# A feed-forward and attention block on eight cores: the up weights and their cast moved ahead of the second chunk's input and statistics

## The chip, the cores and the metric

The kernel runs on one Trainium2 chip, on all eight of its cores. Each core takes one sequence of the batch and works alone: nothing is exchanged. The metric is the device time in microseconds of the slowest core. A core has five engines with an instruction stream each: TensorE (PE, its weight loads PEld), VectorE (DVE), ScalarE (ACT), GpSimd (POOL) and SyncE (SP), which issues the transfers. They wait for each other through semaphores.

## What is computed

For x of 8 sequences, 512 tokens and 128 features each, in float32:

```
x = x + 0.5 * ffn(layernorm(x))
x = x + attention(layernorm(x))      # 16 heads of 64, causal, own layernorm with gamma and beta
x = x + 0.5 * ffn(layernorm(x))

ffn(x):  gate = x @ (w_gate/127).T ; up = x @ (w_up/127).T     # both 384 x 128, int32 values
         return (silu(gate) * up) @ (w_down/127).T             # w_down 128 x 384
```

## The kernel before

The program is written out by hand: each engine's order is the order of its code, and there is no scheduler. The 512 tokens of a core are two chunks of 256 (`CT`), each of two tiles of 128. The change lies in the first feed-forward block, at the start of the program.

**SyncE** issues the loads without waiting, one behind the other: x of chunk 0 (128 KB), the gate weights (`load_ffn(0)`, 192 KB), x of chunk 1, the up weights (`load_ffn(1)`), the down weights (`load_ffn(2)`), and then gamma and beta and the attention's weights.

**A chunk's way through the block** is this. VectorE computes the statistics (`norm(i)`: `stats` L431, `moments` L437, `variances` L442). GpSimd raises the variance to the power -0.5 (`factors(i)`, L235). VectorE normalises (`normed(i)`, L452, into `xn`). TensorE transposes (`ffn_input(m)`, L611). ScalarE copies the result as `xT_hi` (`input_hi(m)`, L303) and VectorE computes the rest, `xT_lo` (`input_lo(m)`, L466), since the products are made in two parts. TensorE multiplies the gate and up weights with xT_hi (`gate_up_hi`, L634) and with xT_lo (`gate_up_lo`, L642), for three blocks j of 128 hidden units. ScalarE applies silu (`silu(m, j)`, L308), VectorE multiplies by the up half (`hidden(m, j)`, L461), TensorE multiplies with the down weights (`down(m, j)`, L653), and VectorE adds the result to x (`ffn_add(m)`, L471).

**The weights** come as int32 and are cast: the gate weights by ScalarE (L316), the up weights by VectorE (L480), the down weights by GpSimd (L251). GpSimd's cast stands in its program behind `pool.wait_ge(normed_ready, 2)`, so it starts when both chunks are normalised.

**TensorE's order** at the start: 11 warm-up matmuls on zeros (L616), `ffn_input(0)`, 2 warm-up matmuls, `gate_up_hi(0, ...)` for gate and then for up, `gate_up_lo(0, ...)`, `ffn_input(1)`, `down(0, 0)`, `down(0, 1)`, `gate_up_hi(1, ...)`, `down(0, 2)`, `gate_up_lo(1, ...)`. So the transposes of chunk 1 stand ahead of the first down product of chunk 0. The first down product waits for the cast down weights and for `hidden(0, 0)`:

```
if m == 0 and j == 0:
    pe.wait_ge(down_weights_ready, 1)
pe.wait_ge(hidden_ready, HJ * m + j + 1)
```

VectorE's order up to the first `ffn_add` is shown with the change.

Of the kernel before, what the change touches and what calls it, by code (L numbers as in the profile page):

```python
# [20 lines left out]
HID = 384  # L21
# [15 lines left out]
def build_program(nc):  # L37
# [10 lines left out]
    with ctx:  # L48
        def sb(name, shape, dt=FP32):
            return ctx.enter_context(nc.sbuf_tensor(name, shape, dt))  # L50

        def sem(name):
            return ctx.enter_context(nc.semaphore(name))
# [16 lines left out]
        wffn_i = sb("wffn_i", [P, WJ * P], I32)  # L70
        wffn = sb("wffn", [P, 2 * HID], FP32R)
# [76 lines left out]
        ffn_loaded = [sem("ld_ffn0"), sem("ld_ffn1"), sem("ld_ffn2")]  # L148
# [3 lines left out]
        gate_weights_ready, up_weights_ready, down_weights_ready = sem("gate_weights_ready"), sem("up_weights_ready"), sem("down_weights_ready")  # L152
# [17 lines left out]
        def chunk(t, c):  # L170
            return t[:, c * CT:(c + 1) * CT]


        def chunk_of(m):
            return (0, 1, 1, 0)[m]
# [4 lines left out]
        def group_cols(i):  # L180
            return slice(GROUPS[i][0] * 2 * P, GROUPS[i][1] * 2 * P)
# [4 lines left out]
        def value_cols(g):  # L186
            return slice(g * SEQ, (g + 1) * SEQ)
# [3 lines left out]
        @block.sync  # L191
        def _(sp):
            def load_x(c):
                sp.dma_start(chunk(xres, c), chunk(x_d, c)).then_inc(x_loaded[c], 16)

            def load_ffn(i):
                cols = slice(i * HID, (i + 1) * HID)
                sp.dma_start(wffn_i[:, cols], wffn_d[:, cols]).then_inc(ffn_loaded[i], 16)

            def load_qk(i):  # L200
                sp.dma_start(wqk[:, group_cols(i)], wqk_d[:, group_cols(i)]).then_inc(qk_loaded[i], 16)

            def load_v(g):
                sp.dma_start(wv[:, value_cols(g)], wv_d[:, value_cols(g)]).then_inc(v_loaded[g], 16)

            load_x(0)
            load_ffn(0)
            load_x(1)
            load_ffn(1)
            load_ffn(2)  # L210
            sp.dma_start(vec[:, :], vec_d).then_inc(vectors_loaded, 16)
            load_qk(0)
            load_v(0)
            for i in range(1, len(GROUPS)):
                load_qk(i)
            sp.dma_start(bout[:, :], bout_d).then_inc(bias_loaded, 16)
            load_v(1)
            sp.dma_start(wo[:, :, :].rearrange("p n d -> p (n d)"), wo_d).then_inc(o_loaded, 16)
            for m in (CHUNKS, CHUNKS + 1):
                sp.wait_ge(ffn_added, m + 1)  # L220
                sp.dma_start(chunk(out_d, chunk_of(m)), chunk(xres, chunk_of(m))).then_inc(stored, 16)
            sp.wait_ge(stored, 16 * CHUNKS)
# [199 lines left out]
        def _(dve):  # L422

            def normed_tile(i, t):

                c = norm_chunk(i)
                return (b_sum[c] if i >= 2 * CHUNKS else chunk(xres, c))[:, t * P:(t + 1) * P]
# [16 lines left out]
            def norm(i, eps):  # L444
                stats(i)
                moments(i)
                variances(i, eps)

            def normed(i):
                dve.wait_ge(factors_ready, i + 1)  # L450
                for t in range(TC):
                    last = dve.tensor_scalar(xn[:, i, t * P:(t + 1) * P], normed_tile(i, t),  # L452
                                             bnmv[:, i, t, 0:1], rstd[:, i, t:t + 1], ALU.subtract, ALU.mult)
                last.then_inc(normed_ready, 1)
# [3 lines left out]
            def hidden(m, j):  # L458
                f, i = m // CHUNKS, chunk_of(m) * HJ + j
                dve.wait_ge(silu_ready, HJ * m + j + 1)  # L460
                dve.tensor_tensor(h_f[:, i, :], h_f[:, i, :], b_gu[f][i][:, CT:], ALU.mult).then_inc(hidden_ready, 1)  # L461

            def input_lo(m):
                f, c = m // CHUNKS, chunk_of(m)
                dve.wait_ge(xT_hi_ready, m + 1)
                dve.tensor_tensor(xT_lo[:, c, :], b_in[f][c], xT_hi[:, c, :].bitcast(FP32), ALU.subtract).then_inc(xT_lo_ready, 1)  # L466
# [7 lines left out]
            dve.wait_ge(x_loaded[0], 16)  # L474
            norm(0, FFN_EPS)
            normed(0)
            dve.wait_ge(x_loaded[1], 16)
            norm(1, FFN_EPS)
            dve.wait_ge(ffn_loaded[1], 16)
            dve.tensor_copy(wffn[:, HID:2 * HID], wffn_i[:, HID:2 * HID]).then_inc(up_weights_ready, 1)  # L480
            input_lo(0)
            normed(1)
            hidden(0, 0)
            hidden(0, 1)
            input_lo(1)
            hidden(0, 2)
# [406 lines left out]
```

## Time and profile before

| | us |
|---|---|
| median of 3 runs | 113.29 (113.27, 113.29, 114.36) |
| profiled execution | 114.32 |
| its span, slowest core (7) | 112.5 |
| spans of the eight cores | 111.0 to 112.5 |
| TensorE busy | 101.8 (90% of the span) |
| VectorE busy | 75.1 (67%) |
| ScalarE busy | 70.5 (63%) |
| GpSimd busy | 48.7 (43%) |
| DMA, share of the 16 engines' span | 10.5% on SyncE's queue |

The span is from the first to the last instruction of a core; the time of the execution has something around it. Busy shares are averages over the whole program. The block of the change is its first tenth, and what counts there is read from the timeline: each row of it has the start in us from the span's start, the duration, engine, line and operation, what is written and what is read, and, in brackets, how long the engine was idle before it and what ended that.

### The profile page before, as it was taken

The page shows a single profiled execution, that of the slowest core. Times are in us where ns is not written, and L with a number is a line of the kernel's source. Part 1 is how long each engine was busy: PE and PEld are TensorE (multiplying, and loading weights), DVE is VectorE, ACT ScalarE, POOL GpSimd, SP SyncE. Part 2 cuts the span into 40 slices and gives each one's busy share as a digit, 9 for nine tenths or more (in the row PEclk, how much of TensorE's full clock was granted, in tenths as well). Part 3 has the DMA queues.
Part 4 walks back from the last instruction along what each step waited for, and adds up shares of the span by engine and source line. Part 5 has one row for each costly group of instructions (what it writes and reads, how often), then busy time and mean ns, then how long its engine had stood idle before and what let it go on. Part 6 is the DMA issues. An engine that isn't in the chain of part 4 may idle for free.

```text
span 112.5 us, 2686 instructions; the slowest of 8 cores (111.0 to 112.5 us)
## 1 busy us (share of the span) xinstructions
PE 101.8 (90%) x1000; PEld 73.1 (65%) x1000; DVE 75.1 (67%) x261; ACT 70.5 (63%) x204; POOL 48.7 (43%) x91
## 2 busy tenths in 40 slices
PE   5947879997799999999999999999999999997890
PEld 2326865543668677786867878688688677665690
DVE  0628467877687599569759957967977964443651
ACT  5114273759969469666956966696696596355330
POOL 4225622354987831920792292076067058012000
PEclk9999999999999999999999999999999999999999
DMA  2879910000000000000000000000000000000002
GB/s 70 187 229 229 315 66 0 3 6 0 3 0 3 6 0 0 0 6 0 0 6 0 0 0 0 9 0 0 6 0 0 9 0 0 0 6 0 0 0 93
DMA packets 2317, 3.52 MB, mean 31 GB/s; under 512 B 384, under 2 KB 1408, under 8 KB 2304
## 3 DMA queue, kind: packets, MB, share of 16 engines
q1 hardware_dynamic: 2304, 3.34, 10.5%
q8 instruction: 8, 0.13, 0.4%
q14 instruction: 5, 0.04, 0.1%
HBM read 3.08 MB, written 0.26 MB: 30 GB/s over the span
## 4 chain that ended last, share of the span: by engine, by line
PE 66%; ACT 11%; DVE 9%; DMA 6%; POOL 2%; issue 2%; SPq 1%; DVEq 0%
PE bank L710 14%; PE bank L761 13%; PE bank L721 8%; DMA wffn_i<-w_ffn 6%; PE bank L782 5%; PE bank L653 5%; ACT prob L347 5%; PE bank L605 5%; DVE bank L514 4%; PE bank L688 3%; PE bank L607 3%; PE bank L606 3%; PE bank L634 2%; POOL prob L274 2%; PE bank L685 2%
## 5 line engine op out<-in xcount | busy, mean ns | idle before, releaser
L274 POOL TENSOR_SCALAR prob<-prob,rrec 128x128 f32<-128x128 f32 (+2 forms) x64 | 32.7, 532 | 34.6 <-DVE rrec L520 34.6
L347 ACT ACTIVATE prob<-bank,negm 128x128 f32<-128x128 f32 (+2 forms) x64 | 32.9, 531 | 8.8 <-DVE negm L514 8.8
L514 DVE CUSTOM_DVE_ANT_0 bank<-bank,mask 128x128 f32<-128x128 f32 (+2 forms) x64 | 29.3, 520 | 2.4 <-PE bank L710 2.1
L710 PE MATMUL bank<-k,q 64*128 64x128 f32 (+3 forms) x128 | 19.7, 443 | 0.5 <-ACT pt L354 0.5
L761 PE MATMUL bank<-pt,v 128*64 128x128 f32 (+1 forms) x288 | 19.4, 287 | 0.5 <-DVE pt L525 0.5
L761 PEld LDWEIGHTS bank<-pt,v 128*64 128x64 f32 x288 | 16.2, 137 | 5.6 <-issue 3.6
L710 PEld LDWEIGHTS bank<-k,q 64*128 64x128 f32 x128 | 11.0, 186 | 6.1 <-issue 3.7
L525 DVE COPY pt<-bank 128x384 f32<-128x384 f32 (+1 forms) x24 | 13.3, 596 | 2.2 <-PE bank L721 2.0
L354 ACT ACTIVATE pt<-bank 128x384 f32<-128x384 f32 (+1 forms) x24 | 11.8, 526 | 4.4 <-PE bank L721 4.2
L721 PEld LDWEIGHTS bank<-ident,prob 64*128 64x128 f32 x320 | 11.1, 139 | 4.3 <-POOL prob L274 4.1
L347 ACT ACTIVATION_READ_ACCUMULATOR prob<-bank,negm 128x1 f32 x64 | 13.4, 209 | 0.0
L721 PE MATMUL bank<-ident,prob 64*128 64x64 f32 x320 | 12.9, 227 | 0.4 <-POOL prob L274 0.3
L235 POOL TENSOR_TENSOR rstd<-vareps,minus_half 128x2 f32<-128x2 f32 x6 | 4.2, 697 | 15.4 <-DVE vareps L442 15.4
L782 PE MATMUL bank<-wo,o 128*128 128x128 f32 x64 | 9.3, 288 | 0.0
L308 ACT ACTIVATE h_f<-bank 128x256 f32<-128x256 f32 x12 | 4.1, 382 | 8.3 <-PE bank L642 8.2
L782 PEld LDWEIGHTS bank<-wo,o 128*128 128x128 f32 x64 | 7.9, 191 | 1.9 <-ACT o L363 1.2
L514 DVE DVE_READ_ACCUMULATOR2_ANT negm<- 128x1 f32 x64 | 9.0, 140 | 0.0
L653 PE MATMUL bank<-wdown,h_f 128*128 128x128 f32 x48 | 7.0, 286 | 1.5 <-DVE h_f L461 1.5
L616 PE MATMUL bank<-zero_bf 128*128 128x512 bf16 x18 | 6.4, 495 | 1.3 <-POOL zero_bf L227 1.3
L653 PEld LDWEIGHTS bank<-wdown,h_f 128*128 128x128 f32 x48 | 5.9, 191 | 2.6 <-DVE h_f L461 1.8
L359 ACT ACTIVATE q<-bank 128x512 f32<-128x512 f32 x6 | 3.6, 598 | 5.5 <-PE bank L607 5.5
L530 DVE COPY k<-bank 128x512 f32<-128x512 f32 x6 | 4.2, 692 | 4.2 <-PE bank L607 4.2
(73 smaller groups left out, 127.5 us busy)
## 6 DMA issues: line engine op xcount, KB each, us to landing
wqk<-w_qk SPq DMA_DIRECT2D x4, 256.0 KB, 7.1
wffn_i<-w_ffn SPq DMA_DIRECT2D x3, 192.0 KB, 6.3
wv<-w_v SPq DMA_DIRECT2D x2, 256.0 KB, 7.2
wo<-w_o SPq DMA_DIRECT2D x1, 512.0 KB, 8.6
xres<-x SPq DMA_DIRECT2D x2, 128.0 KB, 2.9
out<-xres SPq DMA_DIRECT2D x2, 128.0 KB, 1.7
bout<-b_out SPq DMA_DIRECT2D x1, 128.0 KB, 8.3
vec<-vectors SPq DMA_DIRECT2D x1, 1.0 KB, 6.1
```

The costliest lines, as they stand in the source:

```text
L274: last = pool.tensor_scalar(cols, cols, stat(rrec, s, i, h), 1.0, ALU.mult, ALU.mult)
L347: last = act.activation(prob[h][:, s % SLOTS, cols], b_s[s % SLOTS][h][:, cols], ACT.Exp, bias=stat(negm, s, i, h), scale=-1.0, accum_out= ...
L354: act.activation(pt[:, s % SLOTS, 0:blocks, 0:DH], b_s[s % SLOTS][0][:, 0:blocks * DH].rearrange("p (b q) -> p b q", q=DH), ACT.Copy).then ...
L514: last = dve.tensor_tensor_reduce(tile, tile, mask[:, SEQ - P * (q + 1):], scale=-1.0, scalar=-MASKED, op0=ALU.add, op1=ALU.min, accum_out ...
L525: dve.tensor_copy(pt[:, s % SLOTS, 0:blocks, DH:], b_s[s % SLOTS][1][:, 0:blocks * DH].rearrange("p (b q) -> p b q", q=DH)).then_inc(pt_re ...
L605: pe.matmul(dst, lhs[0], rhs[1], start=start, stop=False)
L616: pe.matmul(into[:, :], zero_bf[:, 0:P], zero_bf[:, :], start=True, stop=True)
L653: last = pe.matmul(b_down[f][c][:, t * P:(t + 1) * P], h_f[:, i, t * P:(t + 1) * P], wdown[:, j * P:(j + 1) * P], start=(j, t) == (0, 0), ...
L710: last = pe.matmul(b_s[s % SLOTS][h][:, block_cols(s, i)], q_sb[n % 2][half(h), q * P:(q + 1) * P], k_sb[n % 2][half(h), 0:(q + 1) * P], s ...
L721: last = pe.transpose(b_s[s % SLOTS][part][:, at:at + DH], prob[h][rows, s % SLOTS, b * P:(b + 1) * P], ident[rows, rows])
L761: last = pe.matmul(into[half(h), dst], v_sb[:, g, kt, head * DH:(head + 1) * DH], turned.rearrange("p b q -> p (b q)"), start=start and kt ...
L782: last = pe.matmul(into[:, t * P:(t + 1) * P], o_sb[n % 2][:, q * P:(q + 1) * P], wo[:, n, :], start=start and t == 0, stop=stop and t == ...
```

## The change

SyncE issues the up weights' load ahead of x of chunk 1. VectorE's `input_lo(0)` and its cast of the up weights move ahead of the wait for x of chunk 1 and that chunk's statistics, and `hidden(0, 0)` moves ahead of `normed(1)`.

```diff
             load_x(0)
             load_ffn(0)
+            load_ffn(1)
             load_x(1)
-            load_ffn(1)
             load_ffn(2)
...
             dve.wait_ge(x_loaded[0], 16)
             norm(0, FFN_EPS)
             normed(0)
+            input_lo(0)
+            dve.wait_ge(ffn_loaded[1], 16)
+            dve.tensor_copy(wffn[:, HID:2 * HID], wffn_i[:, HID:2 * HID]).then_inc(up_weights_ready, 1)
             dve.wait_ge(x_loaded[1], 16)
             norm(1, FFN_EPS)
-            dve.wait_ge(ffn_loaded[1], 16)
-            dve.tensor_copy(wffn[:, HID:2 * HID], wffn_i[:, HID:2 * HID]).then_inc(up_weights_ready, 1)
-            input_lo(0)
+            hidden(0, 0)
             normed(1)
-            hidden(0, 0)
             hidden(0, 1)
             input_lo(1)
             hidden(0, 2)
```

On VectorE, before, from the first chunk's `normed` (xn) to the first `ffn_add` (xres), "x2" being one instruction for each of the two tiles or blocks:

```order
L452 TENSOR_SCALAR xn<-xres,bnmv,rstd 128x128 x2
L431 BN_STATS bnst<-xres 128x6 x2
L437 BN_AGGR bnmv<-bnst 128x2 x2
L442 TENSOR_SCALAR vareps<-bnmv 128x2
L480 CAST wffn<-wffn_i 128x384
L466 TENSOR_TENSOR xT_lo<-bank,xT_hi 128x256
L452 TENSOR_SCALAR xn<-xres,bnmv,rstd 128x128 x2
L461 TENSOR_TENSOR h_f<-h_f,bank 128x256 x2
L466 TENSOR_TENSOR xT_lo<-bank,xT_hi 128x256
L461 TENSOR_TENSOR h_f<-h_f,bank 128x256
L471 SCALAR_TENSOR_TENSOR xres<-bank,xres 128x256
```

The same piece of VectorE's order with the change:

```order
L452 TENSOR_SCALAR xn<-xres,bnmv,rstd 128x128 x2
L466 TENSOR_TENSOR xT_lo<-bank,xT_hi 128x256
L479 CAST wffn<-wffn_i 128x384
L431 BN_STATS bnst<-xres 128x6 x2
L437 BN_AGGR bnmv<-bnst 128x2 x2
L442 TENSOR_SCALAR vareps<-bnmv 128x2
L461 TENSOR_TENSOR h_f<-h_f,bank 128x256
L452 TENSOR_SCALAR xn<-xres,bnmv,rstd 128x128 x2
L461 TENSOR_TENSOR h_f<-h_f,bank 128x256
L466 TENSOR_TENSOR xT_lo<-bank,xT_hi 128x256
L461 TENSOR_TENSOR h_f<-h_f,bank 128x256
```

The cast and the first xT_lo have gone from behind the second chunk's three steps of statistics to ahead of them, with xT_lo first of the two, and one of the products h_f stands between the statistics and the second xn.

On SyncE, the first loads (xres is x, wffn_i the feed-forward weights), as a piece of the difference:

```order
 L194 DMA xres<-x 128x256
+L198 DMA wffn_i<-w_ffn 128x384 x2
+L194 DMA xres<-x 128x256
 L198 DMA wffn_i<-w_ffn 128x384
-L194 DMA xres<-x 128x256
-L198 DMA wffn_i<-w_ffn 128x384 x2
```

x of chunk 1 has gone from third place to fourth, and the up weights from fourth to third.

## Rows read from the trace of the kernel before

**Rows 1.** Chain of waits, core 7, first 9 us: start us, duration us, what.

```profile
1.63 0.42 SPq L194
...
2.09 6.30 DMA wffn_i<-w_ffn
```

**Rows 2.** Spans and mean granted TensorE clock, two of the cores.

```profile
core 6: 111.1 us, clock 1.000
core 7: 112.5 us, clock 1.000
```

**Rows 3.** Timeline, core 7: start us, duration us, engine, line, operation, [idle before].

```profile
4.07 0.71 POOL L235 TENSOR_TENSOR rstd<-vareps,minus_half 128x2 f32<-128x2 f32 x1 [2.11 <-DVE vareps L442]
...
4.81 0.60 DVE L452 TENSOR_SCALAR xn<-xres,bnmv,rstd 128x128 f32<-128x128 f32 x2 [0.90 <-POOL rstd L235]
...
5.33 0.48 DVE L431 BATCH_NORM_STATS2 bnst<-xres 128x6 f32<-128x128 f32 x2
...
6.00 0.38 ACT L303 ACTIVATE xT_hi<-bank 128x256 fp32r<-128x256 f32 x1 [0.49 <-PE bank L611]
...
6.37 0.70 POOL L235 TENSOR_TENSOR rstd<-vareps,minus_half 128x2 f32<-128x2 f32 x1 [1.59 <-DVE vareps L442]
...
8.41 0.36 DVE L480 CAST wffn<-wffn_i 128x384 fp32r<-128x384 int32 x1 [2.12 <-DMA wffn_i<-w_ffn]
...
8.83 0.63 PE L634 MATMUL bank<-xT_hi,wffn 128*128 128x256 f32 x3 [1.78 <-DVE wffn L480]
9.02 0.59 DVE L452 TENSOR_SCALAR xn<-xres,bnmv,rstd 128x128 f32<-128x128 f32 x2
...
9.69 0.50 POOL L251 CAST wdown<-wffn_i 128x384 f32<-128x384 int32 x1 [2.62 <-DVE xn L452]
...
10.14 0.75 DVE L461 TENSOR_TENSOR h_f<-h_f,bank 128x256 f32<-128x256 f32 x2 [0.53 <-ACT h_f L308]
...
10.71 1.13 PE L653 MATMUL bank<-wdown,h_f 128*128 128x128 f32 x8 [0.32 <-DVE h_f L461]
...
13.04 0.42 DVE L471 SCALAR_TENSOR_TENSOR xres<-bank,xres 128x256 f32<-128x256 f32 x1 [1.45 <-PE bank L653]
...
19.26 0.60 DVE L452 TENSOR_SCALAR xn<-xres,bnmv,rstd 128x128 f32<-128x128 f32 x2 [0.48 <-POOL rstd L235]
...
19.91 0.44 PE L611 MATMUL bank<-ident,xn 128*128 128x128 f32 x2
```

**Rows 4.** DMA view, core 7, x of chunk 1: size, us from issue to landing.

```profile
xres<-x SPq DMA_DIRECT2D x1, 128.0 KB, 3.7
```

**Rows 5.** Timeline, core 6.

```profile
6.67 0.38 ACT L303 ACTIVATE xT_hi<-bank 128x256 fp32r<-128x256 f32 x1 [2.51 <-PE bank L611]
7.09 0.42 DVE L466 TENSOR_TENSOR xT_lo<-bank,xT_hi 128x256 fp32r<-128x256 f32 x1 [0.15 <-ACT xT_hi L303]
...
7.43 0.59 DVE L452 TENSOR_SCALAR xn<-xres,bnmv,rstd 128x128 f32<-128x128 f32 x2
...
8.09 0.50 POOL L251 CAST wdown<-wffn_i 128x384 f32<-128x384 int32 x1 [1.11 <-DVE xn L452]
...
9.34 1.13 PE L653 MATMUL bank<-wdown,h_f 128*128 128x128 f32 x8 [0.32 <-DVE h_f L461]
...
10.16 1.29 POOL L243 TENSOR_TENSOR wqk_lo<-wqk,wqk_hi 128x512 fp32r<-128x512 f32 x1
...
11.68 0.42 DVE L471 SCALAR_TENSOR_TENSOR xres<-bank,xres 128x256 f32<-128x256 f32 x1 [1.45 <-PE bank L653]
...
13.19 0.69 POOL L235 TENSOR_TENSOR rstd<-vareps,minus_half 128x2 f32<-128x2 f32 x1 [1.74 <-DVE vareps L442]
```

**Rows 6.** Timeline, core 0, GpSimd's cast of the down weights and the first down products.

```profile
8.79 0.50 POOL L251 CAST wdown<-wffn_i 128x384 f32<-128x384 int32 x1 [1.68 <-DMA wffn_i<-w_ffn]
...
9.34 1.16 PE L653 MATMUL bank<-wdown,h_f 128*128 128x128 f32 x8 [0.42 <-POOL wdown L251]
```

**Rows 7.** Windows, core 7: stretch, us, busy by engine, granted clock, DMA share, GB/s.

```profile
6.70:8.80 2.10, 0.35 (x3) 0.15 (x2) 0.39 (x2) 0.00 (x0) 0.37 (x1) 1.00 0.90 300
```

## Prediction, made before the changed kernel was run

> **What bounds the kernel now.** I read the chain of waits first. Its early part is one transfer: the up weights, issued at 2.09 us and landed 6.30 us later, at 8.39 [rows 1]. The rest of the chain is the attention and the second feed-forward block, which the change does not touch. Then the table of cores: core 7 needs 112.5 us and core 6 111.1, both at the full granted clock [rows 2]. The program ends with its slowest core, so the question is what sets the cores apart. The timelines of the first 14 us answer it. I use two marks. **T** is the start of ScalarE's first xT_hi (L303), the input of the first chunk ready for TensorE. **A** is the start of VectorE's first ffn_add (L471), with which the first chunk leaves the block. A is 13.04 on core 7 and 11.68 on core 6 [rows 3, 5]. From A to the end it is 112.5 - 13.04 = 99.5 us on core 7 and 111.1 - 11.68 = 99.4 on core 6. So everything behind A is one fixed block of 99.5 us, and a core's span is A + 99.5.
>
> What sets A before the change? On core 7 VectorE's cast of the up weights (L480) waits for their transfer until 8.41; TensorE's up products start at 8.83, and A follows 13.04 - 8.83 = 4.21 later [rows 3]. On core 6 the weights are there in time, T is 6.67 and A is T + 5.01 [rows 5]. Taking 4.21 off its A, its up products start at 7.47, that is T + 0.80. The profiled execution took 114.32 us against a span of 112.5, so 1.8 lie around the span. The median of the three runs, 113.29, therefore is a slowest core with A = 113.29 - 1.8 - 99.5 = 12.0, which is up weights landing at about 12.0 - 4.63 = 7.4 (4.63 is core 7's A less its cast's start). The profiled execution is one with a later landing, about 1.0 us above the median.
>
> **The change, part by part.** It trades two places in SP's queue and moves four things on VectorE. No operation is added or removed, and no other engine's order changes.
>
> *The two loads.* The up weights are issued third, at 1.63, and x of chunk 1 fourth, at about 2.09 [rows 1]. On core 7 the third transfer (128 KB) landed 3.7 us after its issue, at 5.3; the fourth (192 KB) 6.3 after [rows 1, 4]. The up weights in third place land between 1.63 + 3.7 = 5.3 (as soon as the smaller x did) and 1.63 + 6.3 = 7.9 (as long as they took in fourth place); the third place decides more than the size, so I take a value near the first, under 6.8. For x in fourth place there are bounds: 2.09 + 3.7 = 5.8 if a small transfer keeps its time, 8.4 if a fourth place is as late as it was for the up weights. The total of bytes in front of its end is the same 640 KB as before, so I take the landings that the up weights had: 7.4 in the median execution. The Trainium skill (DMA: Bandwidth & Descriptors, section "Queues, rings and completion order") says that each of the 16 engines consumes descriptors in ring order. By that rule x would land as late as the up weights did, 8.4 on core 7; by the size alone it would be 5.8; both ends stand above without the page.
>
> *VectorE up to the cast.* input_lo(0) now stands ahead of the cast. It needs xT_hi: it started 0.42 after T on core 6, and the next VectorE operation 0.34 after that [rows 5]. So the cast starts at T + 0.76. With T at 6.00 (core 7) and 6.67 (core 6) [rows 3, 5] that is 6.8 and 7.4, later than the weights land, so their wait is gone (at 7.9 they would hold the cast for another 0.5 on core 6). The up products follow a cast's start by 8.83 - 8.41 = 0.42 [rows 3]: T + 1.18 in place of T + 0.80. That is 0.38 lost where the weights had been in time.
>
> *VectorE behind the cast.* Chunk 1's statistics were done while VectorE had nothing else to do; now they queue behind input_lo(0), which waits for chunk 0's way through TensorE and ScalarE. The operation behind the cast starts 0.27 after it: on core 7, cast and input_lo together took 9.02 - 8.41 = 0.61 [rows 3], of which input_lo has the 0.34 above. With 0.28, as a round value on the late side, the statistics start at T + 1.04. From statistics to GpSimd's pow is 6.37 - 5.33 = 1.04, from pow to normed 4.81 - 4.07 = 0.74 [rows 3]: normed(1) can start at T + 2.82. hidden(0,0) stands ahead of it, at 10.14 - 8.83 = 1.31 behind the up products, T + 2.49, and takes its place for 0.34 as well: T + 2.83. Both agree. Before, on core 6, normed(1) started at 7.43, T + 0.76 [rows 5]: it is 2.07 later.
>
> *What is queued behind it.* Two things wait for normed(1). GpSimd's cast of the down weights (L251) waits for it by program order: it started 0.67 after normed on core 7 and takes 0.50 [rows 3], and TensorE starts the down products 9.34 - 9.29 = 0.05 after it where it was the last to come [rows 6]. So down(0,0) starts at T + 2.83 + 0.67 + 0.50 + 0.05 = T + 4.05. And TensorE's transposes of chunk 1 stand ahead of down(0,0) in its order: 19.91 - 19.26 = 0.65 after normed [rows 3], 0.4 long, so T + 3.9, hidden under the cast. hidden(0,0) alone would let down(0,0) start at 10.71 - 8.83 = 1.88 behind the up products, T + 3.06. From down(0,0) to A is 11.68 - 9.34 = 2.34 [rows 5]. On this stretch TensorE is busy throughout with operations whose inputs (xT_hi of chunk 1 at T + 4.3, hidden(0,2) at T + 5.1) come before their turns.
>
> *Sum.* A = T + 4.05 + 2.34 = T + 6.39, before T + 5.01: **1.38 us later** on a core whose weights were in time. The slowest core has the largest T. Core 6's 6.67 is set by the warm-up matmuls, which the change leaves alone, so it will be there again. A = 13.06, span 13.06 + 99.5 = 112.56, time 112.56 + 1.8 = **114.4**. This holds while x of chunk 1 lands before 6.67 + 1.04 = 7.7; the 7.4 of the median execution does. Behind A nothing moves: GpSimd is next waited for at 13.19 on core 6, A + 1.5, and its work in between (mask, first query and key weights) ended at 10.16 + 1.29 = 11.45, 3.4 behind the start of its cast at 8.09 [rows 5]. With the cast at T + 3.5 that is T + 6.9, 1.0 early. Against the profiled execution's own time the sum is other: with x at 8.41, normed(1) starts 0.02 + 1.04 + 0.74 behind it, at 10.21, down(0,0) 1.22 later at 11.43, A at 13.77, 0.73 behind its 13.04, and the time is 114.32 + 0.73 = 115.05.
>
> **The rivals.** *(a) x of chunk 1 lands late* in most executions: 115.05 as just worked out, for any landing L past 7.7 it is L + 5.36 + 99.5 + 1.8. For it: core 7's fourth transfer, and one of three runs at 114.36. Against it: two runs at 113.3, which leave no core past about 7.4, and x has a third fewer bytes than what stood in fourth place. *(b) The change costs nothing*: chunk 1's late statistics stay hidden and only the up products count. Then A is 6.67 + 1.18 + 4.21 = 12.06, the same 12.0 as the median's slowest core: 113.3. For it: normed(1) had slack before, since on core 6 the down products began 1.9 behind it [rows 5]. It decides itself at one point: down(0,0) could start at T + 3.06, so normed(1) would have to start by T + 3.06 - 1.22 = T + 1.84. It starts at T + 2.83 by the rows, 1.0 too late, and the chain through GpSimd has three fixed steps. If beside that most executions of the kernel before were like the profiled one, the comparison would show a gain of 1.0; the three times speak against it. *(c) TensorE's clock falls.* In the first 10 us it will idle about 1.1 us between the low products and the transposes. In a stretch of core 7 where it was busy 0.35 of 2.10 us the granted clock stayed at 1.00, the 2.4 GHz level [rows 7], which speaks against it. If it fell to 1.2 GHz for the 2.34 us behind down(0,0), it would cost up to 2.3: about 116. The Trainium skill (TensorE: Matmul & The Clock Gate, section "Part 4: PE-mode transpose") says that transposes do not count as busy in the way that matmuls do, which is the way that leads there.
>
> **How the numbers follow.** The sum as worked out has 0.55, (a) 0.25, (b) 0.15, (c) 0.03, anything else 0.02. The prediction is 114.4, that case's own range 114.1 to 114.7 (T and the small steps read to 0.1 each). The range 113.9 to 115.3 takes in (a) and leaves out (b) and (c). About 1%, 1.1 us, is what a measurement of this kernel can tell from no change, and 1% over 113.29 is 114.42, in the middle of the likeliest case. So half of the sum's 0.55 falls on each side, a little more above, since unseen waits only add: slower 0.30 + 0.22 + 0.03 = 0.55, within 1% 0.24 + 0.03 + 0.13 = 0.40, faster 0.05.
>
> **What the profile after would show.** Right: no wait of the cast on its transfer; cast at T + 0.76, statistics of chunk 1 at T + 1.04, normed(1) at T + 2.8; ahead of down(0,0) TensorE waits for GpSimd's wdown; A at T + 6.4. Rival (a) shows as VectorE waiting for xres past 7.7, (b) as A at T + 5.4, (c) as a granted clock below 1 in the first 14 us. The prediction is wrong if the distance from A to the end is no longer 99.5, or if the largest T is not near 6.7.

## The result and the profile after

The changed kernel takes 114.54 us (median of 11 runs, 114.37 to 114.74); the kernel before, timed beside it, 113.44. The ratio is 1.0092, with a 95% interval of 1.0067 to 1.0117: slower, by just under 1%. The prediction was 114.4, in a range of 113.9 to 115.3. Medians and ratios, here and below, are over the fast executions; left out are the slow ones, which lie 1.5% or more above a kernel's fastest, most of them with one die at a lower granted clock.

| | before | after |
|---|---|---|
| median, us | 113.44 | 114.54 |
| span of the profiled execution | 112.5 | 112.6 |
| T, largest of the cores | 6.67 | 6.68 |
| A, cores 0 / 6 / 7 | 11.70 / 11.68 / 13.04 | 13.07 / 12.93 / 12.34 |
| A less T, cores whose weights or x came in time | 5.0 to 5.1 | 6.38 to 6.40 (all eight) |

The two profiled executions have nearly the same span, and that is chance: the one before was an execution with a late transfer on cores 4 and 7, 0.9 above its median. The comparison is one of cores and of medians. After the change there is no such late core left; all of them follow T. This is core 0, in the view of the timeline, the rows that answer to [rows 3] and [rows 5]:

```profile
6.68 0.39 ACT L303 ACTIVATE xT_hi<-bank 128x256 fp32r<-128x256 f32 x1 [1.25 <-PE bank L611]
7.09 0.42 DVE L466 TENSOR_TENSOR xT_lo<-bank,xT_hi 128x256 fp32r<-128x256 f32 x1 [1.43 <-ACT xT_hi L303]
7.12 1.35 PE L634 MATMUL bank<-xT_hi,wffn 128*128 128x256 f32 x6
7.44 0.35 DVE L479 CAST wffn<-wffn_i 128x384 fp32r<-128x384 int32 x1
7.70 0.48 DVE L431 BATCH_NORM_STATS2 bnst<-xres 128x6 f32<-128x128 f32 x2
...
8.75 0.70 POOL L235 TENSOR_TENSOR rstd<-vareps,minus_half 128x2 f32<-128x2 f32 x1 [3.72 <-DVE vareps L442]
9.15 0.42 DVE L461 TENSOR_TENSOR h_f<-h_f,bank 128x256 f32<-128x256 f32 x1 [0.48 <-ACT h_f L308]
9.49 0.60 DVE L452 TENSOR_SCALAR xn<-xres,bnmv,rstd 128x128 f32<-128x128 f32 x2
...
10.14 0.44 PE L611 MATMUL bank<-ident,xn 128*128 128x128 f32 x2 [0.97 <-DVE xn L452]
10.16 0.50 POOL L251 CAST wdown<-wffn_i 128x384 f32<-128x384 int32 x1 [0.71 <-DVE xn L452]
...
10.71 1.16 PE L653 MATMUL bank<-wdown,h_f 128*128 128x128 f32 x8
...
13.07 0.42 DVE L471 SCALAR_TENSOR_TENSOR xres<-bank,xres 128x256 f32<-128x256 f32 x1 [1.28 <-PE bank L653]
```

Neither the cast at 7.44 nor the statistics at 7.70 has a wait for a transfer in its brackets: both loads were there, and both operations stood behind xT_lo, which had VectorE idle for 1.43 us. GpSimd had been idle 3.72 us when it could take its pow. That idle time, which the kernel before filled with chunk 1's statistics, is where the loss begins. The chain of waits, the first 14 us of core 4, has xT_lo and the cast on it and no transfer, where before the up weights' had 6.30 us [rows 1]:

```profile
6.68 0.39 ACT xT_hi L303
...
7.09 0.42 DVE xT_lo L466
7.52 0.28 DVE wffn L479
...
7.84 0.62 PE bank L634 x3
...
8.73 0.39 ACT h_f L308
...
9.15 0.42 DVE h_f L461
9.57 0.53 DVE xn L452 x2
...
10.16 0.51 POOL wdown L251
...
10.71 1.16 PE bank L653 x8
```

TensorE's down products follow the end of GpSimd's cast directly, so the cast is the last thing that they wait for. The statistics are not on this chain: from the cast of the up weights it goes through the up products, silu and hidden(0,0) to normed(1). Two ways end at the same moment here. On core 0 the pow ends at 9.45 (8.75 + 0.70), and hidden(0,0), started at 9.15, leaves VectorE free at 9.49. Which of the two costs what is read from the experiments, not from this chain.

### The profile page after: what moved, and what is told of

It is laid out like the page before. It is cut to its first block, busy times and chain, and to the rows that moved or that the text cites. A ratio compares the mean times of both kernels' runs of the same rounds, so it can differ in the third digit from the quotient of the medians.

```text
span 112.6 us, 2686 instructions; the slowest of 8 cores (111.7 to 112.6 us)
## 1 busy us (share of the span) xinstructions
PE 102.8 (91%) x1000; PEld 73.5 (65%) x1000; DVE 75.2 (67%) x261; ACT 70.6 (63%) x204; POOL 48.7 (43%) x91
## 4 chain that ended last, share of the span: by engine, by line
PE 71%; ACT 11%; DVE 10%; POOL 3%; issue 2%; DVEq 0%; POOLq 0%
PE bank L710 14%; PE bank L761 13%; PE bank L721 8%; PE bank L782 5%; PE bank L653 5%; ACT prob L347 5%; PE bank L605 5%; PE bank L616 5%; DVE bank L514 4%; PE bank L688 3%; PE bank L606 3%; PE bank L607 3%; PE bank L634 2%; POOL prob L274 2%; PE bank L685 2%
## 5 line engine op out<-in xcount | busy, mean ns | idle before, releaser
L616 PE MATMUL bank<-zero_bf 128*128 128x512 bf16 x18 | 7.4, 555 | 1.3 <-POOL zero_bf L227 1.3
L461 DVE TENSOR_TENSOR h_f<-h_f,bank 128x256 f32<-128x256 f32 x12 | 4.8, 417 | 3.3 <-ACT h_f L308 3.3
```

The lines of the kernel that those rows point to most:

```text
L616: pe.matmul(into[:, :], zero_bf[:, 0:P], zero_bf[:, :], start=True, stop=True)
```

## The experiments

Times are medians; ratios are to the kernel before, run on the same chip beside them. The kernel before itself had 113.2 to 113.4 in these groups of runs, so a difference of 0.2 between two times means little. T and A are the prediction's marks: the starts of the first xT_hi and of the first ffn_add. A less T is read on each core of a run and does not depend on which core ended last, so it tells more than the time where a tenth of a microsecond counts.

### The two halves of the change

The loads alone, in the kernel before:

```diff
             load_ffn(0)
-            load_x(1)
             load_ffn(1)
+            load_x(1)
```

> Only the two loads are traded; VectorE keeps the order of the kernel before. T is the start of the first xT_hi, A that of the first ffn_add, as in the prediction. My theory: the loss comes from VectorE's order, so this one costs nothing. x of chunk 1 lands at 5.7 to 6.5 us, the cast of the up weights follows its statistics by about 0.9, and A is the later of T + 5.0 and landing + 5.5: 11.7 to 12.0 on the slowest core, span 111.2 to 111.5, time 113.0 to 113.3, ratio 0.99 to 1.00. Rival (the loads are the cause, x of chunk 1 comes too late in fourth place): A near 13.0, time near 114.4, ratio 1.01.

113.69 us, ratio 1.0031 (0.9996 to 1.0066). A miss of 0.4 in the time, with the form of the sum right. x of chunk 1 came later than I had assumed. The worst was core 4, in the timeline:

```profile
7.18 0.49 DVE L431 BATCH_NORM_STATS2 bnst<-xres 128x6 f32<-128x128 f32 x2 [1.20 <-DMA xres<-x]
8.06 0.35 DVE L480 CAST wffn<-wffn_i 128x384 fp32r<-128x384 int32 x1
...
12.69 0.42 DVE L471 SCALAR_TENSOR_TENSOR xres<-bank,xres 128x256 f32<-128x256 f32 x1 [1.37 <-PE bank L653]
```

12.69 - 7.18 = 5.51, the 5.5 expected, but with a landing of 7.2 where I had 6.5 at most. So trading the loads alone trades one late transfer for another and gains nothing: on four of the eight cores of this execution the statistics started only at 6.4 to 7.2.

VectorE's order alone, with the loads of the kernel before:

```diff
-            load_ffn(1)
             load_x(1)
+            load_ffn(1)
```

(against the changed kernel).

> Only VectorE's order is changed; the loads stay as before, the up weights in fourth place. My theory: the whole loss is here. A = T + 6.4 where the up weights land before T + 0.76, else landing + 5.6, so 13.0 to 14.0 on the slowest core, time 114.4 in most executions and up to 115.3 in those with a landing at 8.4; ratio 1.01 or a little more. Rival (the loads are the cause): time as before, 113.3, ratio 1.00.

114.38 us, ratio 1.0110 (1.0072 to 1.0148). This is the changed kernel's time: the loss is VectorE's order. A less T is 6.38 or 6.39 on the six cores whose weights were in time. On core 1, where the cast waited for them until 7.42, A was 13.07, 5.65 behind it, as in the expectation's second branch. One of the eight executions took 115.69, above the 115.3 that I had as the most: cores 1 and 7 ended at 113.4 and 113.9 at the full clock, as later up weights would make them, but its trace was not taken.

### What the order costs, step by step

The cast back ahead of input_lo(0), the statistics still behind both:

```diff
+            dve.wait_ge(ffn_loaded[1], 16)
+            dve.tensor_copy(wffn[:, HID:2 * HID], ...)
             input_lo(0)
-            dve.wait_ge(ffn_loaded[1], 16)
-            dve.tensor_copy(wffn[:, HID:2 * HID], ...)
             dve.wait_ge(x_loaded[1], 16)
             norm(1, FFN_EPS)
```

> The changed kernel with input_lo(0) behind the cast in place of ahead of it; the statistics of chunk 1 stay behind both. My theory: the cast then runs when its weights land, at about 6.0, the up products start at T + 0.8, the statistics at T + 0.76 in place of T + 1.04, normed(1) at T + 2.54, A at T + 6.1: 0.3 less than the changed kernel, time 114.2. So the cast's place is worth 0.3 and the statistics' place the remaining 1.1. Rival (the late up products are the cause, chunk 1 is hidden): A at T + 5.0, time 113.0.

114.17 us, ratio 1.0050 (1.0015 to 1.0086), and A less T is 6.11 or 6.12 on every core, as expected. Core 2:

```profile
5.98 0.36 DVE L478 CAST wffn<-wffn_i 128x384 fp32r<-128x384 int32 x1 [0.62 <-DMA wffn_i<-w_ffn]
6.68 0.38 ACT L303 ACTIVATE xT_hi<-bank 128x256 fp32r<-128x256 f32 x1 [1.49 <-PE bank L611]
7.09 0.42 DVE L466 TENSOR_TENSOR xT_lo<-bank,xT_hi 128x256 fp32r<-128x256 f32 x1 [0.76 <-ACT xT_hi L303]
7.43 0.48 DVE L431 BATCH_NORM_STATS2 bnst<-xres 128x6 f32<-128x128 f32 x2
...
12.79 0.42 DVE L471 SCALAR_TENSOR_TENSOR xres<-bank,xres 128x256 f32<-128x256 f32 x1 [1.28 <-PE bank L653]
```

The up products are 0.38 earlier here than in the changed kernel and A only 0.28, which is the cast's own time ahead of the statistics. Early up products buy nothing by themselves: what counts is when chunk 1's statistics start.

The statistics and normed(1) ahead again as well, with the changed kernel's loads:

```diff
             dve.tensor_copy(wffn[:, HID:2 * HID], ...)
-            input_lo(0)
             dve.wait_ge(x_loaded[1], 16)
             norm(1, FFN_EPS)
-            hidden(0, 0)
+            input_lo(0)
             normed(1)
+            hidden(0, 0)
```

(against the run before it).

> The changed kernel's loads, and on VectorE: cast of the up weights, statistics of chunk 1, input_lo(0), normed(1), hidden(0,0). It differs from the run with the cast ahead of input_lo only in that chunk 1's statistics and normed(1) stand ahead again. My theory: this place is worth the remaining 1.1 us. A is the later of T + 5.0 and landing of x of chunk 1 + 5.3, so 11.7 to 12.4 on the slowest core, time 113.0 to 113.7, ratio 0.997 to 1.002. Rival (the rest of the loss comes from the loads): A near T + 6.1, time 114.2.

113.57 us, ratio 1.0027 (1.0001 to 1.0054). The time is in the expected span and the ratio a hair above. The profiled execution took 114.41, and not for its A: core 3 lost its clock behind it, as told at the end. Core 2 has the latest A, and it follows the landing of x of chunk 1, 12.16 - 6.79 = 5.37:

```profile
6.78 0.38 ACT L303 ACTIVATE xT_hi<-bank 128x256 fp32r<-128x256 f32 x1 [1.81 <-PE bank L611]
6.79 0.49 DVE L431 BATCH_NORM_STATS2 bnst<-xres 128x6 f32<-128x128 f32 x2
...
12.16 0.42 DVE L471 SCALAR_TENSOR_TENSOR xres<-bank,xres 128x256 f32<-128x256 f32 x1 [1.28 <-PE bank L653]
```

Core 3, whose x was in time, has the 5.01 of the kernel before again (10.96 - 5.95):

```profile
5.95 0.38 ACT L303 ACTIVATE xT_hi<-bank 128x256 fp32r<-128x256 f32 x1 [1.73 <-PE bank L611]
...
10.96 0.42 DVE L471 SCALAR_TENSOR_TENSOR xres<-bank,xres 128x256 f32<-128x256 f32 x1 [1.34 <-PE bank L653]
```

So by A less T the loss of 1.38 falls in two: 6.39 to 6.11, 0.28 for the cast's place behind input_lo(0), and 6.11 to 5.01, 1.10 for the place of the statistics and normed(1). The time of the slowest core shows less of the second part, since there a late x of chunk 1 sets A. By the medians the steps are 0.37 (114.54 to 114.17) and 0.60 (114.17 to 113.57), and 0.1 is left. By the ratios they are 0.42 and 0.23%, and 0.27% is left (1.0092, 1.0050, 1.0027), that is 0.5, 0.3 and 0.3 us. The intervals are wide enough for both, and in the ratios the second step is not clear of noise; it is A less T that shows it. What is left agrees with the ratio of the loads alone, 1.0031, and with its reason, an x of chunk 1 that holds the slowest core now and then.

hidden(0,0) and normed(1) traded back, in one execution:

```diff
-            hidden(0, 0)
             normed(1)
+            hidden(0, 0)
```

> The changed kernel with normed(1) ahead of hidden(0,0) again. My theory: normed(1)'s factors and hidden(0,0)'s silu arrive within 0.1 of each other's turn, so normed(1) starts at T + 2.8 either way and hidden(0,0), 0.5 later, still ends before the cast of the down weights. A stays T + 6.4, time 114.4 to 114.6. Rival (hidden's place is part of the loss): A falls by 0.3.

A less T is 6.39 on all eight cores: this edit is worth nothing, as expected. normed(1) now waits for the pow alone and starts at T + 2.80 or 2.81 on every core, against 2.81 or 2.82 in the changed kernel: the statistics' way by itself gives the same start. The one time, 114.70, is 0.1 above the expectation, and the profile shows why: on core 5 T was 7.02, since x of chunk 0 itself landed late (its normed started at 5.57, where [rows 3] have 4.81), and A 13.41 and the span 112.9 followed. Executions of the changed kernel with a slowest core of 112.7 to 113.0 may be such ones; their traces were not taken.

### GpSimd's cast of the down weights

The prediction has it as the last thing that down(0,0) waits for. Without its wait for normed(1), in the changed kernel:

```diff
-            pool.wait_ge(normed_ready, 2)
             pool.wait_ge(ffn_loaded[2], 16)
             pool.tensor_copy(wdown[:, :], ...)
```

> The changed kernel, without GpSimd's wait for normed(1) ahead of its cast of the down weights (the cast then waits for its own load alone, behind the second pow). My theory: the cast is the last thing that down(0,0) waits for; without it the transposes of chunk 1 are, and A falls from T + 6.4 to T + 6.1, 0.3 less: time 114.2, and 1.1 of the loss stays. Rival (the cast of the down weights is beside the path, the transposes end just as late): A stays at T + 6.4. Second rival (this cast is most of the loss): A at T + 5.4, time 113.3.

114.50 us, ratio 1.0079 (1.0043 to 1.0116): nothing gained, a clear miss. A less T is 6.41 to 6.43. Core 0:

```profile
9.39 0.50 POOL L250 CAST wdown<-wffn_i 128x384 f32<-128x384 int32 x1
9.49 1.02 DVE L451 TENSOR_SCALAR xn<-xres,bnmv,rstd 128x128 f32<-128x128 f32 x2
9.84 0.53 POOL L251 MEMSET mask<- 128x512 f32 x1
...
10.57 0.44 PE L610 MATMUL bank<-ident,xn 128*128 128x128 f32 x2 [1.40 <-DVE xn L451]
...
10.85 1.06 PE L652 MATMUL bank<-wdown,h_f 128*128 128x128 f32 x8
```

The cast is 0.8 earlier and off the path, but normed(1) takes 1.02 us where it took 0.60. It lies beside GpSimd's cast and memset and ends just behind the memset. The transposes come 0.43 later, and the gain is eaten. Two explanations were open: a collision of the two engines, or that the transposes decide just as late anyway. The next run moves the cast to where GpSimd is idle:

```diff
             factors(0)
+            pool.wait_ge(ffn_loaded[2], 16)
+            pool.tensor_copy(wdown[:, :], ...)
             factors(1)
             pool.wait_ge(normed_ready, 2)
-            pool.wait_ge(ffn_loaded[2], 16)
-            pool.tensor_copy(wdown[:, :], ...)
```

> The changed kernel with GpSimd's cast of the down weights ahead of its second pow, where GpSimd stands idle in the trace of the changed kernel; the wait for normed(1) stays, behind it. The run without that wait left A at T + 6.4 because normed(1) took 1.02 us beside the cast in place of 0.60. My theory (the two collide): with the cast out of normed(1)'s way its two instructions take 0.34 each again, the transposes are the last thing that down(0,0) waits for, and A is T + 6.1 where the down weights land before 8.2: 0.3 less than the changed kernel, time 114.2. Rival (the cast is beside the path anyway, the transposes decide just as late): A stays at T + 6.4, time 114.5.

Core 7:

```profile
6.97 0.51 POOL L248 CAST wdown<-wffn_i 128x384 f32<-128x384 int32 x1 [2.25 <-DMA wffn_i<-w_ffn]
...
9.49 0.60 DVE L452 TENSOR_SCALAR xn<-xres,bnmv,rstd 128x128 f32<-128x128 f32 x2
...
10.42 1.06 PE L653 MATMUL bank<-wdown,h_f 128*128 128x128 f32 x8
...
12.68 0.42 DVE L471 SCALAR_TENSOR_TENSOR xres<-bank,xres 128x256 f32<-128x256 f32 x1 [0.89 <-PE bank L653]
```

normed(1) is back at 0.60, and A is T + 6.01 (12.68 - 6.67), with 5.99 to 6.01 on five cores: 0.38 earlier than in the changed kernel. That shows both the collision and that this cast was the last thing waited for. Whether the cast or the memset behind it held VectorE in the run before is not told apart, since neither stands beside normed(1) now. That a cast can do it shows on core 1 of this run, where VectorE's cast of the up weights, 0.35 elsewhere, takes 0.52 beside GpSimd's:

```profile
7.23 0.50 POOL L248 CAST wdown<-wffn_i 128x384 f32<-128x384 int32 x1 [2.44 <-DMA wffn_i<-w_ffn]
7.43 0.52 DVE L479 CAST wffn<-wffn_i 128x384 fp32r<-128x384 int32 x1
```

The time is 114.28, ratio 1.0086 (1.0045 to 1.0127), from 6 runs between 113.98 and 115.46. It is not a plain gain, because the pow now stands behind the down weights' landing: on core 4 they landed at 8.4 and A was T + 6.6.

### The slowest core's T

```diff
-            warm(11, b_x)
+            warm(9, b_x)
```

> The changed kernel with 9 warm-up matmuls ahead of the first transposes in place of 11. My theory: the largest T, 6.7, is the end of the warm-ups at the low clock (11 of 0.43 us from 1.33 on, then transposes of 0.6). With 9 of them it falls to about 6.1, A stays T + 6.4 and is 12.5, time 113.9, 0.5 to 0.6 less. Rival (T follows the load and normalising of x of chunk 0): T up to 6.7 as before, time 114.5. Second rival (fewer warm-ups leave the clock low longer and the up products slower): T falls but A by less.

114.65 us, ratio 1.0101 (1.0065 to 1.0137): not the gain of 0.5. The six executions fall in two groups: 114.14, 114.21 and 114.38, which is 0.2 to 0.4 under the changed kernel's 114.54, and 114.92, 114.97 and 115.09, each with one core at 113.1 to 113.3. The second rival, slower up products, was right for that core. The trace is of the second group, 114.92. T fell to 6.0 to 6.4 on seven cores, all with A less T at 6.38 to 6.40; what was left of T there followed the normalising of chunk 0, as the first rival had it (core 0: 6.42, 1.20 behind its normed at 5.22). Core 2 had its T at 6.68 still and A at 13.65. Its timeline:

```profile
7.12 1.73 PE L634 MATMUL bank<-xT_hi,wffn 128*128 128x256 f32 x6
...
8.65 1.48 PE L642 MATMUL bank<-xT_lo,wffn 128*128 128x256 f32 x6
...
9.32 0.81 ACT L308 ACTIVATE h_f<-bank 128x256 f32<-128x256 f32 x2 [2.25 <-PE bank L642]
```

The products take 1.73 and 1.48 where core 0 of the changed kernel has 1.35 and 0.87 for the same ones, so silu is 0.58 later and with it hidden(0,0), normed(1) and A. normed(1) had its factors at about 9.5 and started at 10.07, since the changed order has hidden(0,0) ahead of it: a place that is worth nothing on the other cores costs here, though no run tried this. TensorE there ran longer at its low speed, while the granted clock reads 1.00 throughout; it is the durations that show it. The warm-ups that look idle pay for the products behind them.

### A late x of chunk 1, and TensorE's idle time

```diff
             load_ffn(1)
-            load_x(1)
             load_ffn(2)
+            load_x(1)
```

> The changed kernel with x of chunk 1 issued fifth, behind the down weights too (832 KB in place of 640 up to its end). This puts a price on rival (a) of the prediction, a late x of chunk 1. My theory: it lands at 6.6 to 8.1, as the down weights did in the changed kernel, and A is the later of T + 6.4 and landing + 5.36: 13.1 to 13.5 on the slowest core, time 114.4 to 114.8, ratio 1.010 to 1.013. Rival (a late x costs nothing, since something else always comes later): time 114.5, and no core with A later than its T + 6.4.

115.59 us (three executions: 114.57, 115.59, 115.83), ratio 1.0167 (1.0107 to 1.0227): worse than expected. The price of the late landing is as expected: on core 0 the statistics start at 7.89 and A is 13.27, 5.38 later. But the slowest core, 1, has 113.8, with its statistics at 7.60 and A at 14.31, 6.71 later. Its windows:

```profile
core 1: us, PE busy (x) PEld busy (x) DVE busy (x) ACT busy (x) POOL busy (x), PEclk, DMA share, GB/s
6.00:8.50 2.50, 2.35 (x15) 1.54 (x12) 1.52 (x7) 0.79 (x3) 0.00 (x0) 1.00 1.07 317
8.50:10.00 1.50, 0.04 (x1) 0.00 (x0) 1.04 (x5) 0.26 (x1) 0.70 (x1) 1.00 0.94 171
10.00:12.00 2.00, 1.82 (x11) 1.59 (x12) 1.07 (x3) 0.66 (x2) 1.79 (x4) 0.81 0.87 142
12.00:14.00 2.00, 2.00 (x12) 2.00 (x11) 0.00 (x0) 0.00 (x0) 1.31 (x2) 0.50 0.93 310
```

TensorE did next to nothing from 8.50 to 10.00, and then the granted clock fell: 0.81 in the next stretch and 0.50, the 1.2 GHz level, in the one after. From the start of the down products, 10.61, to A it took 3.70 us in place of 2.34, so the fall cost 1.36. The Trainium skill (TensorE: Matmul & The Clock Gate, section "What's actually happening") puts the two levels down to how busy TensorE has recently been, and this core agrees. But core 5 of the same execution was as idle and kept its clock:

```profile
8.50:10.00 1.50, 0.10 (x1) 0.00 (x0) 1.09 (x5) 0.31 (x2) 0.70 (x1) 1.00 0.80 175
10.00:12.00 2.00, 1.81 (x14) 1.58 (x15) 1.09 (x4) 0.66 (x2) 1.78 (x4) 1.00 1.01 357
```

What separates the two was not settled. The execution of 115.83 has such a core too: core 7 at 114.0, with the mean granted clock at 0.984 as on core 1 here.

### A version that might beat both

```diff
 SyncE:
             load_ffn(0)
-            load_x(1)
 ScalarE, first:
+            act.dma_start(chunk(xres, 1), chunk(x_d, 1)).then_inc(x_loaded[1], 16)
             act.wait_ge(constants_ready, 1)
```

> The kernel before, with the load of x of chunk 1 issued by ScalarE as its first instruction in place of by SyncE in third place; SyncE then issues the up weights third, at 1.63 us in place of 2.09. VectorE's order is that of the kernel before. Two theories of what holds the slowest core of the kernel before (A = 12.0 in its median): if it is the place of the up weights in SyncE's queue, they land up to 0.5 earlier, A falls to 11.7 to 11.8 on the slowest core, time 113.0 to 113.2, ratio 0.996 to 0.999. If it is the bytes that are in flight ahead of them (640 KB either way), their landing and the time stay, 113.4, ratio 1.000.

113.31 us, ratio 1.0003 (0.9977 to 1.0030): no gain. A half of the first theory came true, since no core's cast shows a wait for the up weights, and the last starts at 7.10. But x of chunk 0 now shares its way with x of chunk 1: on core 6 its normed starts at 5.70 where [rows 3] have 4.81, T is 6.91 and A 11.92, against the 12.0 of the median before. The statistics of chunk 0 start at 3.40 to 3.84 on the eight cores, against 2.85 to 3.32 before. I take it that the transfers in flight take from each other; no placing of a single one of them gave anything here.

## Why the prediction was right or wrong

**What bounds the start** held. A core's span is A + 99.5: 112.6 - 13.07 = 99.5 on core 0 after the change. The largest T was 6.68 for 6.67.

**The cast** held: at T + 0.76 (7.44), no wait on its transfer, and its landing, 4.1 to 4.5 behind its issue at 1.63, was under the 6.8 that I took. Of the value of its place the experiments took 0.28 in A for the 0.38 of the up products.

**The statistics** held: T + 1.02 (7.70) for T + 1.04, pow at 8.75, 1.05 behind them, and normed(1) at T + 2.81 for T + 2.83.

**What is queued behind** held: GpSimd's cast 0.67 behind normed(1), down(0,0) at T + 4.03 for T + 4.05, A at T + 6.39 for T + 6.39. The transposes I had at T + 3.9 as the end, under the cast, and the run with the cast moved away put that margin at 0.29 (10.42 for 10.71).

**The transfer of x** is the step that was off, without effect here. I gave x of chunk 1 in fourth place a landing of 7.4; in the profiled execution it landed 4.0 to 4.6 after its issue at 2.09, so by 6.7 at most and inside the bounds of 5.8 and 8.4. With VectorE's old order the same place gave 7.2 on one core and cost the 0.4 by which the run of the loads alone missed. What looks like a property of a place in the queue varies by a microsecond between cores and executions.

**The size** came out 0.14 under the measured time, 114.4 for 114.54. The sum took the largest T of the kernel before's profiled execution. The changed kernel's had just that T, 6.68, and took 114.37; nine of the eleven have a slowest core of 112.7 to 113.0 where it had 112.6. The run with T = 7.02 shows that x of chunk 0 can be late too, and a maximum over eight cores may often find such a case; I had no term for it. I gave 0.55 to slower by over 1% and 0.40 to within 1%, and the ratio, 1.0092, fell within. The line at 1% was itself off as what a measurement can tell from no change: the interval is 0.25% to either side, so the 0.9% is clear of noise.

**The rivals.** (a), a late x of chunk 1, did not happen: the longest of the eleven runs is 114.74. Its price per landing was right where the clock held, 5.36 expected against 5.36, 5.37 and 5.38 on cores 7, 5 and 0 of the run with x in fifth place. (b), hidden statistics, did not happen, and its point of decision was right in kind: with the statistics ahead, A is T + 5.0 again where x is in time. (c), the fall of the clock, I gave 0.03 for this kernel and it did not happen in it, with 0.97 us of idle time ahead of the transposes: no core has a mean granted clock under 0.997 in any of its eleven runs. Half a microsecond more brought it on one core of the profiled run with x in fifth place. I had argued from a row in which TensorE idled about as long and kept its clock [rows 7]; cores 1 and 5 above, with the same idling and not the same clock, show that such a row proves little.

## What to carry to other kernels

An in-order engine's idle time ahead of a wait is a resource: before moving an operation up, look whether what it displaces falls behind a wait on another engine, and follow it through every engine that is next. A cast that is wanted early may go ahead of other work that is ready, but work that waits for something later should not stand ahead of work that is ready. And a wait that looks needless, as GpSimd's on normed(1), may be what keeps two engines apart: take it away only with the timeline of both beside each other.

## What was not expected of the hardware

- **VectorE and GpSimd hold each other up.** A normalising operation of 128 x 128 takes 0.34 us alone; beside GpSimd's cast and memset the two took 0.96 and 0.61, overlapping, 1.02 together in place of 0.60. The Trainium skill (SBUF — State Buffer, section "Who interferes with whom") says that VectorE's tensor_scalar can enter a mode in which it needs the port pair that it shares with GpSimd, and that whoever comes first holds it for the whole instruction. The run agrees: GpSimd's cast had started 0.10 ahead, and VectorE's first operation ended, at 10.45, only when GpSimd's two were through, at 10.37. A second case was in the run with the statistics ahead: core 3 was the earliest core (A at 10.96) and ended last, with 112.6. Its timeline and two of its windows:

```profile
11.89 1.26 POOL L243 TENSOR_TENSOR wqk_lo<-wqk,wqk_hi 128x512 fp32r<-128x512 f32 x1
...
12.22 0.95 DVE L442 TENSOR_SCALAR vareps<-bnmv 128x2 f32<-128x2 f32 x1
```

```profile
12.00:14.00 2.00, 0.45 (x4) 0.45 (x5) 1.82 (x6) 1.62 (x3) 1.84 (x2) 1.00 1.05 353
14.00:16.00 2.00, 2.00 (x14) 1.70 (x13) 0.91 (x3) 0.56 (x1) 0.00 (x0) 0.71 0.36 144
```

  An operation on 2 elements took 0.95 in place of 0.17, up to the end of GpSimd's. TensorE, kept waiting, was busy 0.45 of 2.00 us, and its granted clock then read 0.71. That the one led to the other is an inference; it was not tried apart.
- **The clock fell behind 1.5 us of idling on one core** (1.36 us lost) and not on another with the same idling.
